# A Mamba layer with 64 head pairs: x is turned by VectorE and sixteen SBUF copies instead of TensorE

### Which function is being tuned?

```python
zxbcdt = hidden_states @ in_proj_w.T                # gate | x B C | dt
xBC = silu(conv(xBC, 4 taps) + conv_b)
dt = softplus(dt + dt_bias);  A = -exp(A_log)
xs = x * dt[..., None];  Adt = A * dt
A_cumsum = cumsum(Adt over a chunk)
L = exp(segment_sum(Adt))                            # exp(cs[i] - cs[j]), i >= j
Y_diag = einsum('bhcij,bcjhd->bcihd', (C . B) * L, xs)
states = einsum('bckhn,bhck,bckhd->bchdn', B, exp(A_cumsum[-1] - A_cumsum), xs)
states = recurrence over chunks
Y_off = einsum('bckhn,bchdn,bhck->bckhd', C, states, exp(A_cumsum))
y = (Y_diag + Y_off + D * x) * silu(gate)
y = rms_norm per group of 1024 channels * norm_w
out = y @ out_proj_w.T
```

### Which lines change?

- x of the next pair is turned by VectorE in blocks of 32x32 into `ysq`, and sixteen DMAs inside SBUF put the 4 x 4 blocks in place in `xs` or `xw`, which now alternate: one holds x of the pair, the other takes x times its weights.
- The diagonal uses x itself. dt comes in as log(dt), added to the bias of the exponent that makes the decays; the logarithm, one more turn of a table and one more step of VectorE are done once, at the start.
- The two heads' decays go to two PSUM buffers instead of one, and decays, scores, SiLU of x and the low part of the output weights change their places in the order. GpSimd waits for x to be in place before it writes its squares to `ysq`.

```diff
 # SyncE, in each pair, between the load of wo_raw and the loads of yoff
+                sp.wait_ge(x_blocked, q + 1)
+                flat_x = xb[par][:, :, :].rearrange("p c n -> p (c n)")
+                for a in range(NBLK):
+                    for b in range(NBLK):
+                        sp.dma_start(flat_x[b * BLK:(b + 1) * BLK, a * (SEQ // NBLK):(a + 1) * (SEQ // NBLK)],
+                                     ysq[a * BLK:(a + 1) * BLK, b * (SEQ // NBLK):(b + 1) * (SEQ // NBLK)]).then_inc(x_in_place[b], 16)
 # GpSimd, ahead of its squares
+                for b in range(NBLK):
+                    pool.wait_ge(x_in_place[b], 16 * NBLK * (q + (2 if followed(g, p) else 1)))
 # ScalarE
+                act.wait_ge(z_ready, START + q * 2)
+                act.wait_ge(g_kept, g * 2 + 2)
+                decays(0)
                 act.wait_ge(res_added, START + q + 1)
                 act.wait_ge(tile_added, START + g * 8 - 1)
-                decays(0)
                 if followed(g, p):
                     tap(0)
-                act.wait_ge(m_ready, q * 2 + 1)
                 decays(1)
...
                 act.wait_ge(y_gated, START + q)
+                if followed(g, p):
+                    silu_x(0)
                 for half in range(2):
...
-                    if half == 0 and followed(g, p):
-                        silu(x_next, conv_no(g, p))
                 if followed(g, p):
                     split_hi(0, slot_no(g, p) + 1)
+                    silu_x(1)
 # VectorE; by_block = ysq.rearrange("p (b s c) -> p c b s", b=NBLK, s=BLK)
+            def turn_blocks(x_t):
+                eng.transpose(by_block, x_t.rearrange("p (c b s) -> p c b s", b=NBLK, s=BLK)).then_inc(x_blocked, 1)
...
-                for half in range(2):
-                    dve.wait_ge(x_turned, q * 2 + half + 1)
-                    cs = slice(half * CPB, (half + 1) * CPB)
-                    for dst, kind in ((xs, DT), (xw, WD)):
...
-                    ins.then_inc(xs_ready, 1)
+                dve.wait_ge(ydiag, START + q)
                 scores(0)
                 if followed(g, p):
                     taps_of(x_next, fa, 0, cp, conv_no(g, p))
+                scores(1)
+
+                for b in range(NBLK):
+                    dve.wait_ge(x_in_place[b], 16 * NBLK * (q + 1))
+                w = v[:, WD:WD + 2 * NCH].rearrange("p (c h) -> p c h", h=2)
+                eng.tensor_tensor(xb[1 - par][:, :, :].rearrange("p c (h d) -> p c h d", h=2),
+                                  turned(par).rearrange("p c (h d) -> p c h d", h=2),
+                                  w.unsqueeze(3).to_broadcast([P, NCH, 2, HEAD_DIM]), ALU.mult).then_inc(xw_ready, 1)
+                # then wo_lo, which came after the taps below
 # VectorE, after the chain of states, the taps of half 1 and the scaling of yoff
-                scores(1)
...
+                if followed(g, p):
+                    dve.wait_ge(conv_done, conv_no(g, p) + 1)
+                    dve.wait_ge(sq_added, START + q)
+                    turn_blocks(x_next)
 # TensorE
-                pe.wait_ge(conv_done, conv_no(g, p))
...
-                        ins = eng.transpose(ps_t[:, half, k * P:(k + 1) * P], x_now[:, c * CH:(c + 1) * CH], ident[:, :])
-                    ins.then_inc(x_turned, 1)
+                x_now, x_scaled = turned(par), xb[1 - par]
 # (projection of the next x, two halves, as before)
+                pe.wait_ge(m_ready, q * 2 + 1)
+                project(ps_t, 0, slot_no(g, p), (0,))
                 pe.wait_ge(yoff_scaled, START + q)
+                pe.wait_ge(xw_ready, q + 1)
                 new_states(range(CPB))
                 new_states(range(CPB, NCH - 1))
-                project(ps_t, 0, slot_no(g, p), (0,))
+                project(ps_t, 0, slot_no(g, p), (1,))
 # (yoff)
-                project(ps_t, 0, slot_no(g, p), (1,))
 # (the diagonal, with x_now[:, c, hs] in place of xs[:, c, hs])
```

### What does the profiler show before the change?

The page is one execution under the profiler, slowest core; times in us unless marked ns, Lnnn a source line. Parts: engine busy times, 40 slices in busy tenths (PEclk is TensorE's granted clock), DMA queues, the critical chain, the costliest instruction groups (busy, mean ns, idle before and its releaser), DMA issues.

```text
span 1639.8 us, 33244 instructions
## 1 busy us (share of the span) xinstructions
PE 1609.1 (98%) x9852; PEld 1365.6 (83%) x9852; DVE 1231.1 (75%) x2231; ACT 998.6 (61%) x1971; POOL 799.0 (49%) x503
## 2 busy tenths in 40 slices
PE   4999999999999999999999999999999999999999
PEld 3788888888888888888888888888888888888887
DVE  6678874888758886688857888488874888658873
ACT  4367752777437773477636776367753777447762
POOL 4536660566405763176613676047650567306652
PEclk9999999999999999999999999999999999999999
DMA  7243421343304442044212342124330434203421
GB/s 191 93 119 104 126 60 33 90 116 102 82 12 105 111 102 61 22 123 113 84 48 62 102 122 58 46 70 132 104 85 0 111 101 119 61 23 106 125 59 52
DMA packets 95750, 140.85 MB, mean 86 GB/s; under 512 B 35696, under 2 KB 35824, under 8 KB 95600
## 3 DMA queue, kind: packets, MB, share of 16 engines
q1 hardware_dynamic: 94144, 138.37, 31.7%
q10 hardware_dynamic: 1584, 2.20, 0.4%
HBM read 135.18 MB, written 5.34 MB: 86 GB/s over the span
## 4 chain that ended last, share of the span: by engine, by line
PE 93%; DVE 2%; DMA 1%; issue 1%; ACT 1%; SPq 0%; POOL 0%; ACTq 0%; DVEq 0%; POOLq 0%
PE ps L967 47%; PE ps L1186 16%; PE ps L1153 7%; PE ps L1142 6%; PE ps L1129 6%; PE ps L1111 4%; PE ps L1073 3%; PE ps L1018 1%; DVE xc L701 1%; PE ps L986 1%; DMA rows<-inverse_scales 1%; PE ps L1171 1%; PE ps L977 0%; DMA acc<-x_dram 0%; ACT xc L454 0%
## 5 line engine op out<-in xcount | busy, mean ns | idle before, releaser
L338 POOL TENSOR_TENSOR w_lo<-w_raw,w_hi 128x512 fp32r<-128x512 f32 x145 | 185.3, 1280 | 687.1 <-ACT w_hi L450 653.4
L967 PE MATMUL ps<-xn_hi,w_hi 128*128 128x512 f32 x1160 | 472.4, 407 | 6.0 <-POOL w_lo L338 6.0
L967 PE MATMUL ps<-xn_hi,w_lo 128*128 128x512 f32 x1160 | 454.3, 392 | 0.0
L967 PE MATMUL ps<-xn_lo,w_hi 128*128 128x512 f32 x1160 | 453.0, 390 | 0.0
L578 ACT ACTIVATE ps<-rows,vec 128x128 f32<-128x128 f32 x1024 | 309.0, 354 | 81.4 <-DVE ys L902 47.6
L967 PEld LDWEIGHTS ps<-xn_hi,w_lo 128*128 128x128 f32 x1160 | 218.3, 188 | 48.3
L967 PEld LDWEIGHTS ps<-xn_hi,w_hi 128*128 128x128 f32 x1160 | 219.1, 189 | 46.3 <-issue 7.6
L967 PEld LDWEIGHTS ps<-xn_lo,w_hi 128*128 128x128 f32 x1160 | 219.4, 189 | 39.3
L913 DVE TENSOR_TENSOR y_lo<-ys,y_hi 128x512 fp32r<-128x512 f32 x112 | 90.5, 813 | 155.1 <-ACT y_hi L628 155.1
L628 ACT ACTIVATE y_hi<-ys 128x512 fp32r<-128x512 f32 x112 | 69.8, 629 | 203.1 <-PE ps L1186 203.1
L701 DVE SCALAR_TENSOR_TENSOR xc<-ps,cpar,xc 128x511 f32<-128x511 f32 (+2 forms) x234 | 174.9, 748 | 8.5 <-ACT xc L454 3.0
(11 more groups left out here) (141 smaller groups left out, 2467.5 us busy)
## 6 DMA issues: line engine op xcount, KB each, us to landing
w_raw<-w_in_dram SPq DMA_DIRECT2D x145, 256.0 KB, 3.4
yoff<-exp_cumsum SPq DMA_DIRECT2D x128, 224.0 KB, 3.6
rows<-cumsum_rows SPq DMA_DIRECT2D x64, 256.0 KB, 3.8
wo_raw<-w_out_dram SPq DMA_DIRECT2D x64, 256.0 KB, 2.7
rows<-cumsum_rows SPq DMA_DIRECT2D x64, 192.0 KB, 3.9
rows<-cumsum_rows SPq DMA_DIRECT2D x64, 128.0 KB, 3.9
rows<-cumsum_rows SPq DMA_DIRECT2D x64, 64.0 KB, 4.2
pair_vectors<-ys SPq DMA_DIRECT2D x1, 2112.0 KB, 7.4
```

Source lines behind the costliest of these rows:

```text
L338: eng.tensor_tensor(w_lo[slot][:, :], w_raw[slot][:, :], w_hi[slot][:, :].bitcast(F32), ALU.subtract).then_inc(lo_ready[slot], 1)
L967: ins = eng.matmul(dst[:, h, :], w[slot][:, kt * P:(kt + 1) * P], a[:, kt, h * HALF:(h + 1) * HALF], start=(kt == 0 and n == 0), stop=(kt ...
```

### What were the times without the change?

| | |
|---|---|
| median of 3 runs | 1640.73 us (1640.08 to 1641.11) |
| the profiled execution | 1641.51 us, its span 1639.8 us |
| TensorE busy | 1609.1 us (98%) |
| VectorE busy | 1231.1 us (75%) |
| ScalarE busy | 998.6 us (61%) |
| GpSimd busy | 799.0 us (49%) |
| chain that ended last, by engine | PE 93%, DVE 2%, DMA 1%, issue 1%, ACT 1% |
| chain that ended last, by line | L967 (projections) 47%, L1186 (output) 16%, L1153 (diagonal) 7%, L1142 (yoff) 6%, L1129 (states) 6%, L1111 (transposes of x) 4% |
| DMA | 140.85 MB, mean 86 GB/s |
| granted TensorE clock | 0.997 |

### Faster or slower?

Run time went up by 35.7%.

The changed kernel takes 2226.39 us, the kernel before 1640.92 us in the same runs: 1.357 times as long (95% interval 1.355 to 1.359), 585 us more. The prediction was slower, 1774 us, with a range up to 1850.

A forecast was written before the change was run, and what follows sets the result against it. TensorE bounds a group's pairs, but would wait for x behind turn, issues, landing and product. 56 × 2.5 − 8 × 0.85 = 133 us more, prologue within a microsecond or two: about 1774 us, range 1690 to 1850.

The forecast's parts named there:

- 140 us in the pairs: Pairs inside the groups: 56 of them, each 2.5 us longer than now.
- a small gain at the groups' ends: First pair of each group: x is placed during the group's close, so it only gains, 8 × 0.85 us.
- a wait of 3.3 us: TensorE in each pair: weighted x ready 11.3 us in, only 8.0 us of half projections to fill the time.
- a pair of 19.5 us: Pair inside a group: 11.3 us until weighted x is ready, then 8.2 us of remaining work; 2.5 us over now.
- The issue: SyncE's sixteen DMAs per pair: 0.46 us each, the sixteenth about 7.0 us after the first.
- The turn: VectorE turning the next pair's x after scaling yoff: 1.2 us, blocks ready about 0.4 us after the pair's last product.
- The product of x and its weights: Multiplying x by its weights once the copies have landed: 1.2 us more before the states.
- The landing: Last of the sixteen copies: lands 2.7 us after issue, if it is like wo_raw.
- The close of a group: Group's end: first pair only gains; GpSimd's wait to square eats its slack but stays inside 19.5 us.
- The order: Opposite case: issues at 0.25 us or less, TensorE gapless, 64 pairs shrink 0.85 us, 1587 us; chance of faster 0.11.
- The start: Prologue before the first pair: longer, but within a microsecond or two.

### Why was the prediction right in direction and wrong in size?

**Main cause.** The changed kernel took 2226.4 us against 1640.9, because x now reaches TensorE through a serial line: VectorE turns it, SyncE issues sixteen copies, they land, and VectorE multiplies x by its weights. The sixteen issues are its longest part, 10.08 us a pair, while TensorE has about 8.4 us of other work. With the same bytes in four copies (blocks in the wrong places, the same work otherwise) the kernel took 1789.2 us, with thirty-two copies 2877.4 us. Each issue cost 0.62 to 0.63 us whether it moved 128, 32 or 16 KB. A copy landed 2.4, 1.9 or 1.8 us after its issue. So the cost is SyncE's time per issue and not the bytes: twelve issues fewer per pair gave back 437 of the 585 us, the slower clock behind the longer waits included. Of the 585, about 431 us arose in the pairs (56 intervals of 24.7 us instead of 17.0) and 140 us in the seven closes of groups (96.5 us instead of 76.4); the prediction had 140 us in the pairs and a small gain at the groups' ends.

**What held.** The prediction had VectorE's turn late in the pair, the issues of SyncE as the bound, TensorE idle in front of the states, and the time slower. It had a wait of 3.3 us and a pair of 19.5 us; the trace shows a wait of 6.3 to 6.5 us in seven pairs of a group and a pair of 24.7 us on average.

**Terms that were mis-sized.**

- The issue, forecast at 0.46 us from SyncE's loads of `rows` (four in 1.85 us): 0.63 us for a copy inside SBUF. Fifteen of them in front of the last: 9.5 us instead of 7.0. The loads of `rows` were the wrong ones to take the price from: the kernel before also issued two loads of `yoff`, in 1.18 us or 0.59 each, as this row of it shows (start us, us, SyncE's queue and its line).

```profile
943.91 1.18 SPq L286 DMA_DIRECT2D yoff<-exp_cumsum  x2
```

- The turn, forecast at 1.2 us: 2.15 us, so that it ended 1.2 us after the pair's last product, and not 0.4. It writes with a step of 32 bytes between neighbours; written in plain order it took 1.24 us. The product of x and its weights, forecast at 1.2 us, took 1.99 us with the same step, also with GpSimd idle. In plain order it took 1.49 to 1.92 us, always beside GpSimd's squares; what it takes in plain order with GpSimd idle was not measured.
- On that layout: the page "SBUF — State Buffer" of the Trainium skill (under "Door 1: The DMA port swizzle") says that consecutive accesses to the same 16-byte line of SBUF get full bandwidth, and that each access that crosses to a new line pays a penalty. The turn's 2.14 us against 1.24 agrees with it, and so do the diagonal's products, 2.22 us against 1.97 in plain order.
- The landing, forecast at 2.7 us, took 1.9: this one erred the other way.

**Steps that were missing.**

- The clock. After a wait of 6.3 us TensorE worked 5.7 us at 0.50 of its clock, 1.2 of 2.4 GHz. States and the half projection behind them took 7.2 us in that pair, while with four copies, where TensorE waits 1.1 us, they took 4.4. Other pairs lose less. Over the seven intervals of a group, TensorE was busy 18.39 us a pair with sixteen copies and 16.67 with four, for the same products; the closing rows of the two views (sums over seven pairs, then means) are these.

```profile
sum 173.17, PE 128.71 PEld 110.28 DVE 119.34 ACT 88.24 POOL 90.44; mean PE 18.39 PEld 15.75 DVE 17.05 ACT 12.61 POOL 12.92
sum 124.46, PE 116.69 PEld 99.17 DVE 119.20 ACT 88.77 POOL 89.36; mean PE 16.67 PEld 14.17 DVE 17.03 ACT 12.68 POOL 12.77
```

  The granted clock was 0.83 to 0.92 in the first seven and 1.00 in the others. So the clock took 1.7 us a pair, some 96 us in 56. The granted clock of the whole run fell from 0.997 to 0.877 and was 0.971 with four copies.
- The close of a group. The prediction said that the first pair of a group only gains, and that GpSimd's wait eats its slack only. That pair's own wait was 1.1 us, but the close in front of it grew: GpSimd may write the last pair's squares only after the next group's x has left the shared buffer, and SyncE issues those copies behind the loads of the new group. So TensorE stood 14.4 us at the sums of squares in each of seven closes. With sixteen copies and the squares in another buffer the close fell from 96.5 to 79.1 us and the kernel by 123 us, to 2103.5.
- The order. The prediction took TensorE to be gapless once x lands in time and gave 1587 us for that case. With four copies, the squares in a buffer of their own and x's rows in plain order, no copy is late any more and the kernel still took 1650.4 us, 0.6% over before. VectorE now turns x, adds the residual, makes the scores of both heads and the convolution's taps and multiplies x by its weights, all ahead of the states, and it waits about 1 us in this line for ScalarE's decays. TensorE's own work fell to 16.4 us a pair, but it waited 0.6 to 0.9 us for the product, and a pair took 17.0 to 17.4. So the 0.85 us a pair that the transposes cost was not gained even then. Which part of the line is to blame was not tested.
- The start. The prediction had the longer start within a microsecond or two; the first pair's states began 8.7 us later than before.

Put together for the mean pair: 19.5 forecast, + 2.5 issue, + 0.8 turn, + 0.8 product, − 0.8 landing, + 0.25 diagonal, + 1.7 clock make 24.75 us. Measured were 24.7.

### What carries over to other kernels?

Count DMA issues on the queue that the consumer waits for, and not the bytes: if one engine issues them one after another, n issues delay the last by n times the price of one, and that price is read from copies of the same kind, or from the dearest issue that the trace shows (here 0.59 us and not 0.46). Before work is moved off the busiest engine, lay out the serial line that takes its place and the buffers that it shares; a buffer lent for a moment couples two streams, and the wait shows up where the order of the queue changes, here at a group's close. Stall and clock came together here: gaps of 6.3 us cost TensorE another 1.7 us a pair, gaps of 1.1 us nothing that the trace shows.

### What was new about the hardware?

- An issue of a copy inside SBUF from SyncE's queue holds it 0.62 to 0.63 us for 16, 32 and 128 KB; of the loads from device memory in the same loop, those of `yoff` took 1.25 us for two (0.62 each) and those of `rows` 1.85 us for four. So the price is not one of copies inside SBUF alone; what sets it was not tested.
- VectorE turns 128x1024 f32 values in blocks of 32 in 1.24 us, and in 2.15 us if it writes with a step of 32 bytes.
- VectorE and GpSimd slowed each other where both read SBUF: the low part of the output weights took VectorE 1.48 us beside GpSimd's squares and 0.74 us without them, and two halves of squares took 4.14 us beside VectorE's product and that step, against 2.04 us alone. The product itself, with its step of 32 bytes, took 1.99 us beside the squares and 1.98 without them. The page "SBUF — State Buffer" of the Trainium skill (section "SBUF: two separate sides") says that a VectorE operation with two SBUF inputs and a GpSimd operation that reads SBUF contend for a shared pair of ports. The slowed step of VectorE has both inputs in SBUF and agrees with it; the product, just as long beside the squares as without them, shows none of it.
